# The gate's cast to 16 bits on GpSimd instead of VectorE, in a two-layer gated attention kernel on eight cores

**Trace summary.** The page is one execution under the profiler, slowest core; times in us unless marked ns, Lnnn a source line. Parts: engine busy times, 40 slices in busy tenths (PEclk is TensorE's granted clock), DMA queues, the critical chain, the costliest instruction groups (busy, mean ns, idle before and its releaser), DMA issues. The chain is left out here.

```text
span 171.6 us, 8127 instructions; the slowest of 8 cores (169.2 to 171.6 us)
## 1 busy us (share of the span) xinstructions
PE 152.0 (89%) x3414; PEld 106.1 (62%) x3414; DVE 146.1 (85%) x259; ACT 138.8 (81%) x267; POOL 47.6 (28%) x46
## 2 busy tenths in 40 slices
PE   0988888789889989999999786998999999899991
PEld 0656666668567768766664654765667675685551
DVE  5259997999999989999997759999999799785682
ACT  2199897999799969978699289999969899859770
POOL 6000023323435233452432200222054031220530
PEclk9999999999999999999999999999999999999999
DMA  4952524123544330200202123002120200000021
GB/s 110 240 152 113 96 52 79 29 61 53 92 91 81 60 71 5 53 14 19 52 0 65 34 42 53 2 8 31 27 34 4 34 4 4 6 6 4 4 80 50
DMA packets 27429, 8.64 MB, mean 50 GB/s; under 512 B 24512, under 2 KB 25504, under 8 KB 27392
## 3 DMA queue, kind: packets, MB, share of 16 engines
q1 hardware_dynamic: 26800, 7.41, 20.8%
q10 hardware_dynamic: 416, 0.35, 0.9%
q0 software_dynamic: 176, 0.35, 0.8%
HBM read 2.63 MB, written 0.52 MB: 18 GB/s over the span
## 5 line engine op out<-in xcount | busy, mean ns | idle before, releaser
L387 POOL TENSOR_TENSOR gate_lo<-gate,gate_hi 128x512 f16<-128x512 f32 x22 | 27.0, 1229 | 88.8 <-DVE gate_hi L672 87.5
L397 POOL TENSOR_TENSOR og<-o_r,fac 128x512 f32<-128x512 f32 x14 | 18.1, 1291 | 28.8 <-ACT fac L532 12.0
L721 DVE TENSOR_TENSOR AT<-pAO,CONST 128x1024 f32<-128x1024 f32 x16 | 19.2, 1214 | 1.5 <-PE pAO L949 1.4
L665 DVE SCALAR_TENSOR_TENSOR gate<-pGV,gln 128x512 f32<-128x512 f32 x24 | 16.4, 684 | 1.4 <-ACT gln L465 1.1
L900 PE MATMUL pQK<-F,Whi 128*128 128x512 f16 (+1 forms) x48 | 16.6, 346 | 0.6 <-DVE ki L710 0.4
L465 ACT ACTIVATE gln<-gcap 128x512 f32<-128x512 f32 x24 | 15.2, 632 | 2.3 <-DVE gcap L658 2.2
L445 ACT ACTIVATE gexp<-pGV 128x512 f32<-128x512 f32 x24 | 14.3, 597 | 2.9 <-PE pGV L885 2.3
L901 PE MATMUL pQK<-F,Wlo 128*128 128x512 f16 (+1 forms) x48 | 16.3, 344 | 0.0
L728 DVE TENSOR_TENSOR AT<-pAO,CONST 128x1024 f32<-128x1024 f32 x12 | 14.6, 1219 | 1.6 <-PE pAO L1005 1.5
L884 PE MATMUL pGV<-Whi,F 128*128 128x128 f16 x96 | 13.3, 219 | 2.3 <-DVE gate L665 1.3
L482 ACT ACTIVATE ek<-pC 128x512 f32<-128x512 f32 x24 | 14.3, 595 | 0.0
(11 more groups left out here) (163 smaller groups left out, 406.4 us busy)
## 6 DMA issues: line engine op xcount, KB each, us to landing
Qbd<-QI SPq DMA_DIRECT2D x28, 64.0 KB, 2.0
X<-in_x SPq DMA_DIRECT2D x4, 260.0 KB, 6.6
F<-U0hi SPq DMA_DIRECT2D x14, 64.0 KB, 2.5
F<-U0lo SPq DMA_DIRECT2D x14, 64.0 KB, 2.6
XRES<-in_xres SPq DMA_DIRECT2D x1, 512.0 KB, 3.5
F<-U SPq DMA_DIRECT2D x16, 32.0 KB, 2.0
F<-UL SPq DMA_DIRECT2D x12, 32.0 KB, 2.2
CONST<-in_const SPq DMA_DIRECT2D x1, 336.0 KB, 7.6
```

Source lines behind the costliest of these rows:

```text
L387: nc.gpsimd.tensor_tensor(gate_lo[kh % 2][:], gate[kh % 2][:], gate_hi[kh % 2][:], ALU.subtract).then_inc(gate_lo_ready, 1)
L397: nc.gpsimd.tensor_tensor(og[:, g % PG, :], o_r[g % 2][:], fac[:], ALU.mult).then_inc(og_ready, 1)
L665: nc.vector.scalar_tensor_tensor(gate[kh % 2][:], pGV[:, 0], -1.0 / UW, gln[kh % 2][:], ALU.mult, ALU.max).then_inc(gate_ready, 1)
L721: nc.vector.tensor_tensor(to[:].rearrange("p (a w q) -> p a w q", w=2, q=OWN), pA[:, x, :].rearrange("p (a q) -> p a q", q=OWN).unsqueeze( ...
```

**Starting point.**

| | before |
|---|---|
| time, median of 3 runs | 174.32 us (173.35 to 174.48) |
| profiled execution: its time / its span | 173.46 us / 171.6 us |
| spans of the 8 cores | 169.2 to 171.6 us |
| TensorE busy | 152.0 us (89%) |
| VectorE busy | 146.1 us (85%) |
| ScalarE busy | 138.8 us (81%) |
| GpSimd busy | 47.6 us (28%) |

**Reference program.**

```python
u = _ln4d(x, gamma, beta)                 # mean and variance over 32 channels
f = _unfold(u)                            # 2 neighbours: D = 64
q, k, v, r = f @ Wq * Dk**-0.5, f @ Wk, f @ Wv, f @ Wr
gk = jax.nn.log_sigmoid(f @ Wg1 @ Wg2) / 32.0
gc = jnp.cumsum(gk, axis=2)               # within chunks of 32
q_i, k_i = q * jnp.exp(gc), k * jnp.exp(-gc)
o = (masked q_i @ k_i.T) @ v, and the state carried from chunk to chunk
o = o / jnp.sqrt(jnp.mean(o * o, -1, keepdims=True) + EPS) * gn
y = _deconv1d((o * (r * jax.nn.sigmoid(r))) @ Wo, ct_w, ct_b) + x
```

**Patch.** The cast `gate_hi` of the 22 halves whose subtraction is on GpSimd is done there too, ahead of the subtraction. It is a `tensor_scalar` that multiplies twice by 1.0. Halves 0 and 16 stay on VectorE whole. The lists of all five engines are written in a new order. TensorE's steps get an argument `seen`, which names semaphores whose wait is left out because an earlier wait in the same list implies it. The unused matmuls are spread otherwise: 15 in five places before, 19 in seven places after.

```diff
         @block.gpsimd
+            def split_gate_hi(kh):
+                pool.wait_ge(gate_ready, kh + 1)
+                if kh > 1:
+                    pool.wait_ge(c_done, kh - 1)
+                nc.gpsimd.tensor_scalar(gate_hi[kh % 2][:], gate[kh % 2][:], 1.0, 1.0, ALU.mult, ALU.mult).then_inc(gate_hi_ready, 1)
...
-            split_gate_lo(1); split_gate_lo(2); split_gate_lo(3); split_gate_lo(4); split_gate_lo(5); split_gate_lo(6)
-            split_gate_lo(7); split_gate_lo(8); split_gate_lo(9); gated_out(0); split_gate_lo(10); gated_out(1)
...
+            split_gate_hi(1); split_gate_lo(1); split_gate_hi(2); split_gate_lo(2); split_gate_hi(3); split_gate_lo(3)
+            split_gate_hi(4); split_gate_lo(4); split_gate_hi(5); split_gate_hi(6); split_gate_lo(5); split_gate_lo(6)
+            split_gate_hi(7); split_gate_lo(7); split_gate_hi(8); gated_out(0); split_gate_lo(8); split_gate_hi(9)
...
         @block.vector
...
-            max_gate(1); split_gate_hi(1); decay_q(0); center(3); cap_gate(2); decay_k(0); max_gate(2); norm_x(2)
-            decay_q(1); split_gate_hi(2); cap_gate(3); decay_k(1); max_gate(3); split_lo(2); decay_q(2)
...
+            cap_gate(1); prepare_head(1, pHead[1]); weights_hi(1); max_gate(1); weights_lo(1); decay_q(0); decay_k(0)
+            cap_gate(2); center(3); prepare_norm(1); max_gate(2); decay_q(1); decay_k(1); cap_gate(3); norm_x(2)
...
         @block.tensor
-            def sum_gate(kh, r_before):
+            def sum_gate(kh, r_before, *, seen=""):
 
                 n = (kh >= KH0) + (kh >= KH0 + NA)
-                pe.wait_ge(gate_lo_ready, kh + 1)
+                if "gate_lo_ready" not in seen:
+                    pe.wait_ge(gate_lo_ready, kh + 1)
...
-            mean_x(2); multiply_head(0, pHead[0]); keep_clock(8, pGV[:, 0, 0]); project_z(0); project_q(0)
-            multiply_head(1, pHead[1]); project_v(0); multiply_gate(1, pO); var_x(2); project_z(1); project_k(0)
-            keep_clock(1, pC); sum_gate(0, 0); project_v(1)
...
+            mean_x(2); multiply_head(0, pHead[0]); keep_clock(6, pGV[:, 0, 0]); project_z(0); project_q(0); project_k(0)
+            multiply_head(1, pHead[1]); project_v(0); multiply_gate(1, pO); keep_clock(4, pC)
+            project_z(1, seen="gate_ready"); var_x(2)
+            project_v(1); sum_gate(0, 0); project_z(2); project_v(2); mean_x(3); sum_gate(1, 0); project_k(1)
```

More of the change, by code:

```diff
@@ L368, in _ @@
             sp.dma_start(XRES[:, :], xres).then_inc(xres_in, DMA)
[L369 to L374, removed]
+            load_group(1); load_group(2); spread_first(0); spread_first(1); load_group(3); spread_q(1); load_group(4)
+            load_group(5); spread_q(2); load_group(6); spread_q(3); load_group(7); spread_q(4); spread_q(5); spread_q(6)
+            spread_q(7); load_group(8); load_group(9); load_group(10)
+            sp.wait_ge(v_done, 15)
+            load_group(11); load_group(12); load_group(13); load_group(14); load_group(15); store_early(); store_late(0)
+            store_late(1); store_late(2); store_late(3)
             sp.wait_ge(z_stored, (len(PIECES) - HEADS0) * DMA)
@@ new lines, in _ @@
+            log_ms(0); decay_exp_k(5); gate_exp(8); decay_exp_q(6); gate_log(8); decay_exp_k(6); square_o(1)
+            sigmoid_log(1); gate_exp(9); factor(0); gate_log(9); copy_v(8); exp_r(2); copy_r(2); gate_exp(10)
+            decay_exp_q(7); decay_exp_k(7); gate_log(10); sigmoid_log(2); decay_exp_q(8); decay_exp_k(8); log_ms(1)
+            gate_exp(11); exp_r(3); copy_r(3); gate_log(11); square_o(2); factor(1); decay_exp_q(9); decay_exp_k(9)
+            copy_v(9); sigmoid_log(3); decay_exp_q(10); decay_exp_k(10); gate_exp(12); log_ms(2); exp_r(4); gate_log(12)
@@ new lines, in _ @@
+            gate_exp(19); square_o(8); split_hi(7); decay_exp_q(18); decay_exp_k(18); gate_log(19); copy_hi(2)
+            sigmoid_log(8); log_ms(8); gate_exp(20); exp_r(9); copy_r(9); gate_log(20); square_o(9); decay_exp_q(19)
+            decay_exp_k(19); copy_v(19); sigmoid_log(9); log_ms(9); exp_r(10); copy_r(10); gate_exp(21); factor(8)
+            gate_log(21); decay_exp_q(20); decay_exp_k(20); sigmoid_log(10); square_o(10); factor(9); exp_r(11)
+            gate_exp(22); copy_r(11); gate_log(22); decay_exp_q(21); decay_exp_k(21); sigmoid_log(11); log_ms(10)
@@ L582, in _ @@
+            factor(15)
         @block.vector
@@ new lines, in _ @@
+            decay_q(19); cap_gate(21); factor_log(9); max_gate(21); decay_q(20); decay_k(20); mask_scores(11, 0)
+            out_r(10); cap_gate(22); cap_exp_r(11); mask_scores(12, 0); max_gate(22); mask_scores(12, 1); decay_k(21)
+            decay_q(21); factor_log(10); cap_exp_r(12); out_r(11); cap_gate(23); mask_scores(13, 0); factor_log(11)
+            decay_q(22); out_r(12); mask_scores(13, 1); decay_k(22); max_gate(23); cap_exp_r(13); mask_scores(14, 0)
+            out_r(13); decay_q(23); factor_log(12); decay_k(23); mask_scores(14, 1); store(4); cap_exp_r(14)
@@ L940, in scores0 @@
                 else:
-                    pe.wait_ge(q_spread[g % 2], (g + 1) // 2 * (H * DMA))
-                pe.wait_ge(ki_ready, kh + 1)
+                    if "q_spread" not in seen:
+                        pe.wait_ge(q_spread[g % 2], (g + 1) // 2 * (H * DMA))
+                if "ki_ready" not in seen:
+                    pe.wait_ge(ki_ready, kh + 1)
                 if g > 0 and x == 0:
-                    pe.wait_ge(at_ready, 2 * g)
+                    if "at_ready" not in seen:
+                        pe.wait_ge(at_ready, 2 * g)
                 for line in range(2 * TILES):
@@ L952, in scores0, with attend0 @@
                 a.then_inc(a_done, 1)
-            def attend0(g, x):
+            def attend0(g, x, *, seen=""):
                 kh = 2 * g + x
-                pe.wait_ge(at_ready, 2 * g + 2)
-                pe.wait_ge(v_ready, kh + 1)
+                if "at_ready" not in seen:
+                    pe.wait_ge(at_ready, 2 * g + 2)
+                if "v_ready" not in seen:
+                    pe.wait_ge(v_ready, kh + 1)
                 if x == 0 and g > 0:
                     if ends_layer(g - 1):
-                        pe.wait_ge(o_r_ready, g)
-                    else:
-                        pe.wait_ge(msln_ready, g)
+                        if "o_r_ready" not in seen:
+                            pe.wait_ge(o_r_ready, g)
+                    else:
+                        if "msln_ready" not in seen:
+                            pe.wait_ge(msln_ready, g)
                 for j in range(TILES):
@@ L969, in attend0, with scores_early @@
                 o.then_inc(att_done, 1)
-            def scores_early(g):
+            def scores_early(g, *, seen=""):
                 kh = halves_of(g)[0]
                 keys = KI1[kh - KH0].rearrange("p (q s) -> p q s", q=QL)
-                pe.wait_ge(qi_ready, kh + 1)
-                pe.wait_ge(ki_ready, kh + 1)
-                pe.wait_ge(at_ready, masks_before(g, 0))
+                if "qi_ready" not in seen:
+                    pe.wait_ge(qi_ready, kh + 1)
+                if "ki_ready" not in seen:
+                    pe.wait_ge(ki_ready, kh + 1)
+                if "at_ready" not in seen:
+                    pe.wait_ge(at_ready, masks_before(g, 0))
                 for x in range(2):
@@ L995, in scores_late @@
                 if x == 0:
-                    pe.wait_ge(qi_ready, kh + 1)
-                    pe.wait_ge(ki_ready, kh + 1)
-                pe.wait_ge(at_ready, masks_before(g, x))
+                    if "qi_ready" not in seen:
+                        pe.wait_ge(qi_ready, kh + 1)
+                    if "ki_ready" not in seen:
+                        pe.wait_ge(ki_ready, kh + 1)
+                if "at_ready" not in seen:
+                    pe.wait_ge(at_ready, masks_before(g, x))
                 for j in range(TILES):
@@ L1007, in scores_late, with attend_early @@
                 a.then_inc(a_done, 1)
-            def attend_early(g):
+            def attend_early(g, *, seen=""):
                 kh, b = halves_of(g)[0], g - G0
                 m = masks_before(g, 0)
-                pe.wait_ge(at_ready, m + 1)
-                pe.wait_ge(v_ready, KH0 + 2 * (b + 1))
+                if "at_ready" not in seen:
+                    pe.wait_ge(at_ready, m + 1)
+                if "v_ready" not in seen:
+                    pe.wait_ge(v_ready, KH0 + 2 * (b + 1))
                 if ends_layer(g - 1):
-                    pe.wait_ge(o_r_ready, g)
+                    if "o_r_ready" not in seen:
+                        pe.wait_ge(o_r_ready, g)
                 else:
@@ L1027, in attend_early, with attend_late @@
                     o.then_inc(att_done if w == 1 else first_lines, 1)
-            def attend_late(g):
+            def attend_late(g, *, seen=""):
                 kh, b = halves_of(g)[0], g - G0 - NA
                 m = masks_before(g, 0)
-                pe.wait_ge(at_ready, m + 2)
```

(100 more changed lines are left out.)

225 lines of the change are left out of this document (94 added, 131 removed).

**Outcome.** Run time went up by 1.6%.

After the change the kernel takes 177.27 us (median of 4, 176.39 to 180.44) against 174.40 us before. The ratio is 1.0163, with a 95% interval of 1.0105 to 1.0221: it got slower.

The account below looks back on a forecast made before the run. The prediction took the order on VectorE, busy 67.43 of 70 us from 20 to 90 us, to set the pace. Terms: 174.3 - 2.3 - 1.0 - 0.5 + 0.6 = 171.1 us; forecast 171.3 us, range 168.0 to 175.8.

Parts of the forecast that it names:

- half of VectorE's relief in the first layer comes through: First layer: 15 casts off VectorE free 6.3 us, TensorE's gaps pass at most 4.6 us, half counted: 2.3 us gained.
- TensorE's gaps of 4.6 us: From 20 to 90 us TensorE is busy 65.41 of 70 us; its gaps were the most that could be gained.
- The 1.0 us counted for the second layer: Second layer: 7 casts off VectorE free 2.9 us, of which a third was counted as gained, 1.0 us.
- GpSimd's cast was taken as free: GpSimd, each half: two operations take 2.3 us, output product 1.3 us per group, well within the half's 4.3 us.
- a longer chain hidden by two buffers: Gate chain of each half: up to 0.75 us longer with the cast on GpSimd, with two buffers to hide it.
- The new orders and waits left out: Engine lists in new order and TensorE's omitted waits: together counted as 0.5 us gained.
- The cast's time on GpSimd: GpSimd: no row had the cast there, so its subtraction of the same tile, 1.17 us, was the upper bound.
- TensorE's waits for the low half: TensorE before the change: waits of only 0.8 us in all for the low half, cited beside the longer gate chain.
- The term of 0.6 us for four more clock matmuls and a slower start of each layer: Start of each layer: longer gate chain, plus four more clock-keeping matmuls, counted as 0.6 us lost.
- The strongest way to the other side: TensorE, at 93%, already limits; longer gate chain costs 0.1 us in each of 24 halves: 176.5 us; slower over 1%: 0.20.

**Why the prediction was wrong.**

The forecast was 171.3 us (168.0 to 175.8), faster; measured were 177.27 us against 174.40, slower by 1.63% (1.05% to 2.21%).

**The main cause.** The loss lies in the second layer, and its new orders make most of it. In the profiled executions the second layer starts within 0.3 us of where it did (103.2 and 103.5 us, means of eight cores), but the last matmul of its last cumulative sum starts 4.2 us late (147.3 and 151.5 us) and the span ends 2.4 us late. With the cast kept on GpSimd and the orders from half 17 on (the second of the second layer's eight) set back to the old ones, the kernel took 175.14 us, 0.46% over before (0.17% to 0.75%): some 2.0 of the 2.8 us that 1.63% make were gone. What remained is the price of the moved cast under a first layer with new orders and a second with old ones. The edit also put that part's waits back and took six unused matmuls out of the ending; the latter had only filled waits, since on every core the instruction behind them started within 0.08 us of its own input. Which step of the new order costs what was not tried. One part can be named: in the new order TensorE stands still for 1.05 to 1.6 us, between two matmuls without a wait, ahead of that last cumulative sum. Five more unused matmuls put in there took 1.5 us, the pause became 0.2 us shorter, and the kernel 1.2 us slower. By that the pause, 1.2 us as a mean of eight cores, would be more than half of the 2.0 us. This is an estimate from one pair of runs: the run in which the pause was gone had 1.9 us of other work moved ahead of the same sum, and its time stayed (ratio 1.0154), so it doesn't decide.

**The step that failed first: that half of VectorE's relief in the first layer comes through, 2.3 us.** The prediction took VectorE at 67.4 of 70 us busy as what sets the pace. When the casts were left out and nothing put in their place, which takes 8.8 us off VectorE, the kernel got 0.66% slower (0.22% to 1.09%). (What orders fitted to that lighter VectorE would give was not tried.) An engine that is 96% busy need not be the one that the others wait for. Here TensorE had waited 3.3 us in all between 20 and 90 us (mean of eight cores), of which 0.9 us for the gate. After the change it waited 5.1 us there, mainly for the transfers into F and Qbd, 2.6 us in place of 0.2. TensorE's gaps of 4.6 us were read as room for a gain, though only some of them ended with something of VectorE's. The 1.0 us counted for the second layer failed in the same way: relieved of 2.9 us there, VectorE waited 13.9 us in place of 7.3, and the layer got longer.

**The step left out: GpSimd's cast was taken as free, up to a longer chain hidden by two buffers.** Moved alone, with all orders as before, it made the kernel 6.2 us slower (180.36 us, ratio 1.0374). An operation of VectorE that has all its inputs in SBUF and begins while GpSimd is at one doesn't end until that is over: gcap (the step cap_gate, 24 times 128x512) went from 487 to 678 ns on the slowest cores, and U0lo took 1.46 us in place of 0.754 and ended 0.56 us after GpSimd did; o_r, which reads PSUM, kept its 0.68 us. In sum VectorE got back 7.5 of the 9.2 us, with 4.7 us of it on gcap, which stands in the gate's chain. A cast of the same size on GpSimd that nobody waits for, added to the kernel without casts, cost 1.8%, some 3.1 us (ratios 1.0243 and 1.0066), so about half of the price is blocking and not the longer chain. The trace before had the sign: gcap took 0.426 us in the median and up to 1.43 us there. The Trainium skill, in "SBUF — State Buffer", section "Who interferes with whom", says that a VectorE instruction with two inputs in SBUF, where GpSimd's reads SBUF too, or one in a 2-port mode such as tensor_scalar can enter, contends with GpSimd, and that the later of the two is blocked outright, while one with at most one SBUF input outside those modes isn't touched. By that rule, the traces agree: fac_ln (two SBUF inputs, 692 to 781 ns) and gcap (tensor_scalar) got longer, o_r did not. Only the block isn't of the whole instruction: gcap, 0.42 us when undisturbed, ended 0.28 us after GpSimd's.

**The new orders and waits left out: 0.5 us gained was forecast.** In the first layer the new orders and what came with them were worth about 5 us (it ended at 103.5 us, against 108.3 with the cast moved alone), all of it spent on undoing the price of the move: gcap is back at 12.3 us in total (11.6 before, 16.3 with the cast moved alone), and the layer is as long as it was. With the cast put back on VectorE, right behind the gate, under the new orders, the kernel took 184.54 us. In the second layer the new orders lost 2.0 us. The sum needed one term for each layer, with opposite signs.

**What was right.** The cast's time on GpSimd was bounded by 1.17 us; it is 0.617 us. TensorE's waits for the low half stayed small, 0.2 us from 20 to 90 us after, 0.3 us before (means of eight cores). The term of 0.6 us for four more clock matmuls and a slower start of each layer was not tested apart, but the traces leave little of it: those of the ending filled waits only, the first gate_lo starts at 19.1 us on core 3 (19.3 us before, core 6), and that of the second layer 0.3 us late. The terms add up to 171.1 us, and the forecast says 171.3.

**The strongest way to the other side** was named with 176.5 us, less than 1 us off. Of its two reasons one holds: nothing is gained on VectorE. The other, 0.1 us for each half from the longer chain, does not: the first 16 halves lost 0.3 us altogether, and the loss came from the second layer's orders. That its number came so near is luck.

**What to carry to other kernels.**

Before work goes from VectorE to GpSimd, look which VectorE operations it will run beside: those with all inputs in SBUF stop for it where they begin second, those that read PSUM don't, and the price lands on whatever chain they stand in. A busy share says who has much to do, not whom the others wait for; leaving the work out once, under the orders at hand, tells what the relief alone is worth, here less than nothing. When a move comes with new orders for every engine, judge it stage by stage: here the orders won 5 us in one layer, which only paid for the move, and lost 2 us in the other. And an experiment that takes a delay away must not put other work in its place: the one that removed TensorE's pause did, and so didn't tell its price.

**What the runs showed of the hardware that was not expected.**

- GpSimd and VectorE hold each other up, and who starts first decides which. With the cast moved alone, an instruction of gcap that began inside one of GpSimd's ended 0.28 to 0.29 us after it in all 80 cases of the eight cores, whether 0.5 or 1.1 us of GpSimd's was still to come; undisturbed it takes 0.42 us. GpSimd's own cast, 617 ns, took up to 1,106 ns, and its subtraction, 1,161 ns, up to 1,685 ns.
- TensorE stood still for 1.05 to 1.6 us at one and the same count of instructions on all eight cores, between two matmuls without a wait, behind 128 short matmul records that ran in 2.4 us. Five more matmuls in front left it at that count; with the waits put back it sat 35 records earlier, which is the same count of instructions within one, and lasted 1.44 to 1.99 us; 16 slower records between the two groups of 64 removed it. All such pauses over 0.55 us in all kernels here, after the first 20 us, stand at places in TensorE's stream that are multiples of 256 instructions apart, within one, and at most of these places there is none. That points to the supply of instructions; the supply itself was not traced. The Trainium skill, in "Runtime: NRT & Kernel Launch", section "Instruction fetch mechanics", has it that engines fetch their instructions on their own, in blocks of 256, and that the cost of crossing into the next block is mostly hidden. By that rule, the traces agree in the distance of 256 and in that most crossings show nothing; behind a dense run one was not hidden here.
- After the pause, 1.60 us long there, the granted clock of core 4 was 0.50, that is 1.2 GHz, from 150 to 153.4 us; core 7 had the same pause and kept 1.00. With the pause removed all eight cores kept 1.00 from 140 to 165 us.
